# Three attentions: first steps reordered over more PSUM banks, and two output products put ahead of the scores

**Profile.** The page is one execution under the profiler, slowest core; times in us unless marked ns, Lnnn a source line. Parts: engine busy times, 40 slices in busy tenths (PEclk is TensorE's granted clock), DMA queues, the critical chain, the costliest instruction groups (busy, mean ns, idle before and its releaser), DMA issues.

```text
span 2006.8 us, 32034 instructions
## 1 busy us (share of the span) xinstructions
PE 1929.3 (96%) x12018; PEld 1599.8 (80%) x12018; DVE 1402.5 (70%) x2804; ACT 764.3 (38%) x1599; POOL 592.9 (30%) x389
## 2 busy tenths in 40 slices
PE   8797899999889999999999998999999999999999
PEld 2133798998768888888888886899999999999987
DVE  7998567767756666666666667666666666666685
ACT  2242534434453333334334343333333333333333
POOL 5897201101042222233233224122222222222212
PEclk9999999999999999999999999999999999999999
DMA  6003100100021011111011001010010101010001
GB/s 156 33 0 64 40 19 30 32 19 9 2 74 38 25 46 38 33 38 39 30 38 44 21 22 53 17 38 27 27 38 16 46 17 46 17 38 27 27 1 42
DMA packets 29767, 68.54 MB, mean 34 GB/s; under 512 B 6192, under 2 KB 8368, under 8 KB 29616
## 3 DMA queue, kind: packets, MB, share of 16 engines
q1 hardware_dynamic: 28944, 65.71, 10.8%
q10 hardware_dynamic: 672, 0.79, 0.2%
HBM read 60.13 MB, written 2.10 MB: 31 GB/s over the span
## 4 chain that ended last, share of the span: by engine, by line
PE 83%; DVE 7%; POOL 4%; issue 4%; ACT 1%; DMA 0%; DVEq 0%; POOLq 0%; ACTq 0%
PE ps_y L427 7%; PE ps_y L429 7%; PE ps_y L428 7%; PE ps_q L429 7%; PE ps_q L428 7%; PE ps_q L427 7%; PE ps_kv L427 6%; PE ps_s L740 6%; PE ps_kv L429 6%; PE ps_kv L428 6%; POOL pv_prod L1386 3%; PE ps_qT L721 3%; PE ps_pT L753 2%; PE ps_oT L775 2%; PE ps_oT L427 1%
## 5 line engine op out<-in xcount | busy, mean ns | idle before, releaser
L1328 POOL TENSOR_TENSOR rnorm<-meansq,mhalf 128x5 f32<-128x5 f32 (+1 forms) x128 | 159.2, 1244 | 948.6 <-DVE meansq L1739 948.6
L1735 DVE TENSOR_REDUCE sumsq<-squares 128x5 f32<-128x640 f32 (+1 forms) x128 | 113.5, 887 | 277.2 <-ACT squares L1098 277.2
L927 ACT ACTIVATE oT_hi<-ps_oT 32x128 fp32r<-32x128 f32 (+3 forms) x256 | 103.9, 406 | 413.3 <-PE ps_oT L429 244.4
L427 PE MATMUL ps_kv<-wqkv_hi,hT_hi 128*128 128x256 f32 x768 | 224.7, 293 | 1.8 <-DVE qk_hat L1754 1.8
L429 PE MATMUL ps_kv<-wqkv_hi,hT_lo 128*128 128x256 f32 x768 | 217.8, 284 | 0.0
L428 PE MATMUL ps_kv<-wqkv_lo,hT_hi 128*128 128x256 f32 x768 | 217.6, 283 | 0.0
L427 PE MATMUL ps_y<-wo_hi,oT_hi 128*128 128x512 f32 x512 | 212.4, 415 | 1.5 <-DVE oT_lo L1458 1.5
L427 PE MATMUL ps_q<-wqkv_hi,hT_hi 128*128 128x512 f32 x512 | 203.0, 396 | 0.0
L429 PE MATMUL ps_q<-wqkv_hi,hT_lo 128*128 128x512 f32 x512 | 202.9, 396 | 0.0
L429 PE MATMUL ps_y<-wo_hi,oT_lo 128*128 128x512 f32 x512 | 202.8, 396 | 0.0
L428 PE MATMUL ps_q<-wqkv_lo,hT_hi 128*128 128x512 f32 x512 | 202.3, 395 | 0.0
(11 more groups left out here) (382 smaller groups left out, 4743.4 us busy)
## 6 DMA issues: line engine op xcount, KB each, us to landing
stage<-in_l_qkv SPq DMA_DIRECT2D x72, 384.0 KB, 3.0
stage<-in_l_o SPq DMA_DIRECT2D x36, 512.0 KB, 3.6
v_by_head<-v_padded SPq DMA_DIRECT2D x32, 66.0 KB, 3.5
ctxn<-in_ctx SPq DMA_DIRECT2D x8, 256.0 KB, 4.7
x<-in_x SPq DMA_DIRECT2D x4, 512.0 KB, 7.5
ctxT<-in_ctxT SPq DMA_DIRECT2D x1, 2048.0 KB, 8.0
out_x<-x SPq DMA_DIRECT2D x8, 256.0 KB, 2.0
o_l<-o_by_head SPq DMA_DIRECT2D x24, 64.0 KB, 2.4
```

The source lines that it names most:

```text
L427: pe.matmul(out, sh, mh, start=(k == 0), stop=False)
L927: return act.activation(out, in_, ACT.Copy)
L1328: pool.tensor_tensor(rs[:, 0:k], ms[:, 0:k], mhalf[:, 0:k], ALU.pow).then_inc(sem("rnorm"), 1)
L1735: dve.tensor_reduce(ss[:, 0:nq], sq[:, 0:nq * d].rearrange("p (h c) -> p h c", h=nq), AX.X, ALU.add)\
```

**Old kernel.**

| | us |
|---|---|
| median of 3 runs | 2009.88 (2006.81 to 2012.17) |
| profiled execution's own time | 2008.64 |
| its span in the profile | 2006.8 |
| TensorE (PE) busy | 1929.3 (96%) |
| VectorE (DVE) busy | 1402.5 (70%) |
| ScalarE (ACT) busy | 764.3 (38%) |
| GpSimd (POOL) busy | 592.9 (30%) |

**Computes.**

```python
kv = jnp.concatenate([context, latents], axis=1)
q = (latents @ Wq).reshape(bsz, q_len, 32, 128)   # then by heads
k = (kv @ Wk).reshape(bsz, kv_len, 8, 128)
v = (kv @ Wv).reshape(bsz, kv_len, 8, 128)
q = rms_norm(q, q_norm_w)
k = rms_norm(k, k_norm_w)
scores = jnp.einsum('bhgqd,bhkd->bhgqk', qg, k) * scale
probs = softmax(scores)
out = jnp.einsum('bhgqk,bhkd->bhgqd', probs, v)
return out.reshape(bsz, q_len, 4096) @ Wo
```

**Patch.** At the start of attentions 3 and 4 the second step's keys and values go to bank `oT` and its queries to bank `y`, with no wait for the first step's copies; the third step's products are made before the loop, in `kv` and `q`; the nine `keep_busy` products are gone, and `norm_T` stands in other places. The first `values` waits until bank `oT` is read. In attention 2 the fourth pair product goes to bank `y`, and its copies come after the first exponentials. In odd steps of attention 2 the first two of the output's nine products, which need only `oT_hi`, come before the scores.

```diff
+        def kv_bank(l, n):
+            return ps["oT" if n == l.n0 + 1 and not l.paired else "kv"]
+        def q_bank(l, n):
+            return ps["y" if n == l.n0 + 1 and not l.paired else "q"]
+        def pair_bank(m):
+            return ps["y" if m == 3 else "kv"]
...
+                def free_at(n):
+                    return 0 if n == l.n0 + 1 and not l.paired else n - 1 if n == l.n0 + 2 and not l.paired else n
+
+                def keys_values(n, t, slot, g):
...
-                    pe.wait_ge(sem("v_lo"), n)
-                    pe.wait_ge(sem("hat_k"), n)
+                    if n != l.n0 + 1:
+                        pe.wait_ge(sem("v_lo"), free_at(n))
+                        pe.wait_ge(sem("hat_k"), free_at(n))
...
                 def values(n, v):
                     pe.wait_ge(sem("pT_lo"), n + 1)
-                    pe.wait_ge(sem("v_lo"), n + 1)
+                    pe.wait_ge(sem("v_lo"), n + 2 if n == l.n0 else n + 1)
+                    if n == l.n0:
+                        pe.wait_ge(sem("hat_k"), n + 2)
...
+                def first_out(n, slot):
+                    pe.wait_ge(sem("oT_hi"), n + 1)
+                    pe.wait_ge(sem("x_add"), n)
+                    for w in (WOh, WOl):
+                        pe.matmul(ps["y"][:, :], oTh[:, 0:P], w[slot][:, 0, :], start=(w is WOh), stop=False)
+
+                def rest_out(n, slot):
+                    pe.wait_ge(sem("oT_lo"), n + 1)
+                    for h in range(l.o_chunks):
+                        c = slice(h * P, (h + 1) * P)
+                        if h:
+                            pe.matmul(ps["y"][:, :], oTh[:, c], WOh[slot][:, h, :], start=False, stop=False)
+                            pe.matmul(ps["y"][:, :], oTh[:, c], WOl[slot][:, h, :], start=False, stop=False)
+                        last = pe.matmul(ps["y"][:, :], oTl[:, c], WOh[slot][:, h, :], start=False,
+                                         stop=(h == l.o_chunks - 1))
+                    last.then_inc(sem("y_mm"), 1)
...
-                for t in range(4):
+                for t in range(3):
                     norm_T(phase, t)
                 pe.wait_ge(sem("ctx_lo"), KD)
+                pe.wait_ge(sem("x_ff"), phase // 2 * T)
                 if l.paired:
...
                     pair_kv(0, 0, 0, slots[0])
+                    norm_T(phase, 3)
                     queries(n0, 0, slots[0])
...
                 else:
-                    project(n0, 0, slots[0], 0)
-                    for t in range(4, T):
-                        norm_T(phase, t)
+                    keys_values(n0, 0, slots[0], 0)
+                    norm_T(phase, 3)
+                    queries(n0, 0, slots[0])
+                    norm_T(phase, 4)
+                    norm_T(phase, 5)
+                    keys_values(n0 + 1, 1, slots[0], 0)
+                    norm_T(phase, 6)
+                    queries(n0 + 1, 1, slots[0])
+                    norm_T(phase, 7)
                     transpose_qk(n0)
-                    project(n0 + 1, 1, slots[0], 0)
+                    keys_values(n0 + 2, 2, slots[0], 0)
                     pe.wait_ge(sem("ln_lo"), phase * T)
                     scores(n0)
+                    queries(n0 + 2, 2, slots[0])
...
-                            if i == 0 and s == 0 and l.norm_eps is not None:
-                                keep_busy("y", 9)
-                            project(n + 2, u % T, slots[u // T], i * 2 + (s + 2) // T)
+                            if n > n0:
+                                project(n + 2, u % T, slots[u // T], i * 2 + (s + 2) // T)
                             transpose_qk(n + 1)
...
+                            split = u >= T and (s - 1) % T > 0
+                            if split:
+                                first_out(n - 1, slots[(s - 1) // T % 2])
                             if u >= T:
                                 scores(n + 1)
-                            if n > n0:
+                            if split:
+                                rest_out(n - 1, slots[(s - 1) // T % 2])
+                            elif n > n0:
                                 project_out(n - 1, (s - 1) % T, slots[(s - 1) // T % 2], 2 * i + (s - 1) // T)
```

More of the change, by code:

```diff
@@ L657, in project @@
                 def project(n, t, slot, g):
+                    keys_values(n, t, slot, g)
+                    queries(n, t, slot)
+                def free_at(n):
+                    return 0 if n == l.n0 + 1 and not l.paired else n - 1 if n == l.n0 + 2 and not l.paired else n
+                def keys_values(n, t, slot, g):
                     if t == 0:
@@ L668, in project @@
                             st_ = lambda H, k: tile_of(H, k, t, 0)
-                        last = passes(ps["kv"][:, j * 2 * d:(j + 1) * 2 * d],
+                        last = passes(kv_bank(l, n)[:, j * 2 * d:(j + 1) * 2 * d],
                                       [(st_(HTh, k), st_(HTl, k), WQh[slot][:, k, HG * d:cols],
@@ L672, in project @@
                     last.then_inc(sem("kv_mm"), 1)
-                    queries(n, t, slot)
                 def queries(n, t, slot):
-                    pe.wait_ge(sem("hat"), n)
-                    passes(ps["q"][:, 0:HG * d],
+                    if l.paired or n != l.n0 + 1:
+                        pe.wait_ge(sem("hat"), free_at(n))
+                    passes(q_bank(l, n)[:, 0:HG * d],
                            [(tile_of(HTh, k, t, 1), tile_of(HTl, k, t, 1),
@@ L682, in pair_kv @@
                 def pair_kv(m, t, j, slot):
-                    pe.wait_ge(sem("v_lo"), l.n0 + m)
-                    pe.wait_ge(sem("hat_k"), l.n0 + m)
+                    if m != 3:
+                        pe.wait_ge(sem("v_lo"), l.n0 + (3 if m == 4 else m))
+                        pe.wait_ge(sem("hat_k"), l.n0 + (3 if m == 4 else m))
                     st_ = lambda H, k: H[:, k, 2 * t + j, :, :].rearrange("p j s -> p (j s)")
-                    passes(ps["kv"][:, 0:4 * d],
+                    passes(pair_bank(m)[:, 0:4 * d],
                            [(st_(HTh, k), st_(HTl, k), WQh[slot][:, k, HG * d:(HG + 4) * d],
@@ L815, in attention @@
                 else:
-                    project(n0, 0, slots[0], 0)
-                    for t in range(4, T):
-                        norm_T(phase, t)
+                    keys_values(n0, 0, slots[0], 0)
[7 more added lines that the diff above has]
+                    norm_T(phase, 7)
                     transpose_qk(n0)
-                    project(n0 + 1, 1, slots[0], 0)
+                    keys_values(n0 + 2, 2, slots[0], 0)
                     pe.wait_ge(sem("ln_lo"), phase * T)
                     scores(n0)
+                    queries(n0 + 2, 2, slots[0])
                 last_i = l.groups // 2 - 1
-                pe.wait_ge(sem("x_ff"), phase // 2 * T)
                 for i in range(0, l.groups // 2):
@@ L1087, in v_and_squares @@
                     act.wait_ge(sem("av_mm"), n - 3)
-                    kv = ps["kv"][:, 0:l.tiles * 2 * d].rearrange("p (j c) -> p j c", j=l.tiles)
+                    kv = kv_bank(l, n)[:, 0:l.tiles * 2 * d].rearrange("p (j c) -> p j c", j=l.tiles)
                     if l.norm_eps is not None:
@@ L1097, in v_and_squares @@
                         act.wait_ge(sem("q_mm"), n + 1)
-                        act.activation(sq[:, 0:HG * d], ps["q"][:, 0:HG * d], ACT.Square).then_inc(sem("squared"), 1)
+                        act.activation(sq[:, 0:HG * d], q_bank(l, n)[:, 0:HG * d], ACT.Square).then_inc(sem("squared"), 1)
                 def q_pair(n):
@@ L1110, in v_pair @@
                     copy(Vsh[:, pair_slots(t, V_RING), j * d:(j + 1) * d],
-                         ps["kv"][:, 0:4 * d].rearrange("p (g c) -> p g c", g=2)[:, :, d:2 * d]).then_inc(sem("v_hi"), 1)
+                         pair_bank(m)[:, 0:4 * d].rearrange("p (g c) -> p g c", g=2)[:, :, d:2 * d]).then_inc(sem("v_hi"), 1)
                 def qT_out(n):
@@ L1165, in attention @@
                 norm_hi(phase, 6)
+                if not l.paired:
+                    v_and_squares(n0 + 1, 1)
                 norm_hi(phase, 7)
@@ L1169, in attention @@
                     v_pair(n0 + 1, 2, 1, 0)
-                    v_pair(n0 + 1, 3, 1, 1)
-                else:
-                    v_and_squares(n0 + 1, 1)
                 last_i = l.groups // 2 - 1
@@ L1183, in attention @@
                             exps(n)
+                        if l.paired and n == n0:
+                            v_pair(n0 + 1, 3, 1, 1)
                         u, p = (s + 2) % (2 * T), i + (s + 2) // (2 * T)
@@ L1746, in hats @@
                     dve.wait_ge(sem("qkT_mm"), n - 1)
-                    kv = ps["kv"][:, 0:l.tiles * 2 * d].rearrange("p (j c) -> p j c", j=l.tiles)[:, :, 0:d]
+                    kv = kv_bank(l, n)[:, 0:l.tiles * 2 * d].rearrange("p (j c) -> p j c", j=l.tiles)[:, :, 0:d]
                     k_out = qkh[p][:, HG * d:nq * d].rearrange("p (j c) -> p j c", j=l.tiles)
```

(20 more changed lines are left out.)

**Estimate beforehand.** TensorE, busy 96% of the span, was taken to bound the kernel, so only its waits and discarded work can be won. 4.5 + 1.2 + 4 + 3 = 12.7 us off 2009.9 gives about 1997 us, between 1991 and 2004.

**Effect.** Change in run time: -1.0%.

The changed kernel takes 1988.01 us, median of 4 runs (1986.55 to 1991.9), against 2009.98 us before (median of 4 runs, one more than in the table above): 22.0 us less, a ratio of 0.9895 with an interval of 0.9874 to 0.9915. The prediction was 1997 us with 1991 as its lower end: the way was right and the size was missed, 12.7 us forecast against 22.0.

What follows compares the result with a forecast made beforehand.

Steps and rivals of the forecast that it cites:

- Starts of attentions 3 and 4: Filled stalls and removed filler products, less newly exposed waits, win about 4 us in attention 3 and 3 us in attention 4.
- Odd steps of attention 2: Two output products fill the scores' wait for transposed queries; less switching cost, 0.25 to 0.45 us a step, about 4.5 us.
- Start of attention 2: The fourth pair product no longer waits for the key copy, which wins 1.2 us.
- The fillers: Nine filler products go at the first step of attentions 3 and 4, counted as 2.37 and 2.33 us won.
- The new waits: Third step's transpose, copies and normalisation exposed 1 to 2 us in attention 3; exposed softmax in attention 4, unsized.
- The way to the other side: TensorE idles through first softmax of attentions 3 and 4, clock halves, odd steps win nothing: about 2018 us; slower 0.03.

**Why the prediction was right in its way and wrong in its size.**

- **What bounds the kernel.** The prediction held that TensorE bounds it and that only its waits and idle products can be won. That is right: the stretches that became shorter are those in which TensorE waited, and the time fell from 2009.98 to 1988.01 us.

- **The main cause.** TensorE's real work was put into waits on the normalisations and copies of other engines. With attention 2's part alone (two output products ahead of the scores, a fourth pair product in its own bank) the kernel took 2000.87 us against 2009.4; with the second step's products of attentions 3 and 4 in banks of their own, and the transposes of the normed x moved between them, 1993.18 us; with the third step's products right behind them too, 1988.01 us. So 8.5 us of the medians come from attention 2, 7.7 us from the banks and the moved transposes together, and 5.2 us from the third step's products (by the lengths of the stretches in the traces 8.1, 5.9 and 6.8 us). How the middle share is split between banks and transposes was not measured.

- **Starts of attentions 3 and 4: the step that failed.** The prediction gave them 4 and 3 us; 7.1 and 5.8 us were measured from the first transposes of the normed x to the second scores. That is 5.9 of the 9.3 us that the sum lacked. For attention 4 it looked only from the first scores on, where about 2.6 us were won, and put the stretch ahead of them at nothing; 3.2 us were won there. (The third step's key and value products, which the change moves ahead of the scores, are left out on both sides of this count.) That stretch held waits that real work could fill: 1.69 us for the low part of the normed x, 0.58 us for the normed queries and 0.57 us for the normed x itself. Attention 3 had a stall of the same kind, 1.56 us, which the prediction did count; there 4.8 us were won ahead of the first scores, of them some 1.6 us because TensorE no longer ran at half clock behind that stall, and 2.3 us behind them.

- **Odd steps of attention 2: right mechanism, too small a term.** The prediction took 0.25 to 0.45 us a step, 4.5 us in all, because it charged the switch between two kinds of products. The step gained 0.46 us in 13 of 14 cases, 6.0 us: the room between the transposes and the scores was 0.89 us long, of which the transposes need 0.35, and both products fit in with their dearer first one (0.32 and 0.23 us start to start). The listed idle time of 0.29 us is less than that room, since it is counted from the modelled end of the transposes. With these two products put back behind the scores, twelve of the steps became 0.46 to 0.48 us longer; the thirteenth ran at a lower clock.

- **Start of attention 2.** 1.2 us predicted for the fourth pair product, 1.6 us measured up to the second scores, the moved transposes of the normed x included.

- **The fillers: the wrong reason.** The sum took 2.37 and 2.33 us for nine filler products at each start that would no longer be executed. Taken out of the kernel before, and nothing else changed, they won nothing: the kernel took 2011.67 us against 2009.4. The third step's key product still started 3.58 us after the scores in attention 3 and 4.09 us in attention 4, exactly as with the fillers, now behind idle waits of 2.89 and 3.04 us. What the change removed was this wait for the second step's key copy, of which the fillers were only the visible part; so time of about their length did go, but not because they were work. It went because the third step's products need only the first step's copies once the second step has banks of its own.

- **The new waits: oversized.** The prediction charged 1 to 2 us in attention 3, and an unnamed part in attention 4, for the first softmax, the copies and the third step's normalisation that would now lie open. They were open before: the second scores waited 1.29 and 1.23 us then and 1.27 and 1.18 us now. Really new are 0.38 us for the key copy in attention 3 and 0.37 us for the probabilities in attention 4.

- **The way to the other side.** A half clock behind the first softmax of attentions 3 and 4 was the rival, for about 2018 us, a figure that the prediction doesn't add up. It did not come in the changed kernel, whose granted clock is 1.00 from 572 to 600 us and from 1226 to 1256 us. It did come where a wait was left bare: 0.58 and 0.66 in the stretches behind the waits of the kernel without fillers, 0.72 and 0.70 with the third step's products put back behind the scores.

- **How much of the 22.0 us is clock.** Runs at the same mean granted clock of 0.991 had spans of 2010.1 to 2010.5 us before and 1990.1 us after, at 0.992 they had 2007.3 to 2008.9 and 1987.6 us (after the change one run each). So about 20 us belong to the change itself, and some 2 us to how many half-clock stretches the runs happened to have. The 1.6 us of clock in attention 3 are luck of one execution in this sense: with the same instructions there, in the kernel that changes attention 2 alone, the clock stayed at 1.00 behind that stall and fell behind the one in attention 4 instead. The change takes both stalls away.

**What to carry to other kernels.**

Filler products ahead of a wait cost nothing here, since the wait outlasted them, and without them the clock fell. Before counting on their length, look at what ends the wait behind them, and remove that (here by a second pair of banks, so that the next products need not wait for the copies of the last). When real work can move into a stall, count every stall of the stretch from its first instruction on, not only those behind the place of the edit. And judge a change of a few tenths of a per cent by the steps in the trace beside the median, since stretches at half clock elsewhere can be larger than the effect.

**What the runs showed of the hardware.**

The granted clock falls to half for a few microseconds in places that are not the same from one execution to the next, with the same instructions: it was 0.61 over 225 to 232 us in one kernel and 1.00 in another whose work there is identical. The kernel before ran at mean clocks of 0.991 to 0.994, and its time went with them in the main, from 2011.87 to 2012.28 us in the runs at 0.991 down to 2006.56 to 2007.65 us in those at 0.994. The page "TensorE: Matmul & The Clock Gate" of the Trainium skill (Part 1: The HAM clock gate) says that the monitor behind the gate runs free of the program and that the same kernel therefore differs from run to run. That the low clock moves from one run to another is what these traces show; what moves it, no run here shows. At full clock a product of 256 columns starts 0.12 us after the last, and in the slow stretch of attention 3 before (granted 0.50) 0.21 us after it, which are the two levels, 2.4 and 1.2 GHz.

The low clock came behind waits of 1.56 to 3.04 us at the starts of attentions 3 and 4, but not behind each. The same wait went both ways: behind 1.56 us in attention 3 the clock was 0.50 in the kernel before and 1.00 in the one that changes attention 2 alone, and behind 1.69 us in attention 4 it was 1.00 and 0.63. Behind 1.18 to 1.29 us, ahead of the second scores, it stayed at full clock in the kernel before and in the changed one.
